# Cross-attention by pairs of heads in place of groups of four, with the maxima split on VectorE and turned by TensorE

### What does this kernel compute?

```python
scores = jnp.einsum('bhqd,bhkd->bhqk', Q, K) * scale
dist = (query_pos[:, :, None] - key_pos[:, None, :]).astype(scores.dtype)
bias = -_slopes(NUM_HEADS)[None, :, None, None] * dist[:, None, :, :]
scores = jnp.where(mask[:, None, :, :] == 0, -jnp.inf, scores + bias)
m = jnp.max(scores, axis=-1, keepdims=True)
e = jnp.exp(scores - m)
attn = e / (1.0 + jnp.sum(e, axis=-1, keepdims=True))
out = jnp.einsum('bhqk,bhkd->bhqd', attn, V)
out = out.transpose(0, 2, 1, 3).reshape(b, q_len, DIM)
return out @ W_o.T
```

### What does the change do?

The unit of the attention becomes a pair of heads, eight in all. Maxima (8 a pair) and transposes (one item a pair) form one ring over the two PSUM buffers; 11 of its 72 items stand ahead of the first exp unit, the rest is spread over the exp units. VectorE, right behind the last maximum of a pair, guards the maxima and splits them in three bf16 parts, placed as columns 96 to 98 of zeroed 128x128 tiles. TensorE transposes four such tiles, and VectorE copies rows 96 to 98 out of PSUM into the rows of the queries. The DMAs of the rows are gone. Values are multiplied a tile of two heads at a time; a tile of the pair before and one of the present pair, which write different blocks of rows, are put side by side where both exist. The copies out of that bank are by pairs, the sums of the heads and the divisions go by group, the weights of the feed-forward part are loaded by the queue of SyncE in place of that of GpSimd, and the rows of the bias and of ones change places.

```diff
-ROWS_A = NPAIR * HD + 3
-ROWS_B = ROWS_A + 3
-ONES0 = NPAIR * HD
+MAX0 = NPAIR * HD
+BIAS0 = MAX0 + 3
+ROWS = BIAS0 + 3
+HP = 2
+U = H // HP
+PER_G = HG // HP
...
+    eng.dma_start(Kg[g][BIAS0:ROWS], scratch["kbd"][:, g * HG:(g + 1) * HG, :]).then_inc(k_ld[g], 16)
+    eng.dma_start(Kg[g][MAX0:BIAS0], io["ones"][3:6]).then_inc(k_ld[g], 16)
...
+        PB = 12
+        PT = here("PT", [P, PB, HP, CH])
+        NM = HP * LT
+        half, nmax, allm = here("half", [P, 2, NM, 2]), here("nmax", [P, NM]), here("allm", [P, NM])
+        mrest, mcols = here("mrest", [P, NM]), here("mcols", [P, NM, P])
...
+        ROW_AT = [0] * U
+        RING = U * (UA + 1)
+        RING_EARLY = UA + 3
+        RING_OVER, RING_LAST = KT * (U - 2) + 6, 4
+        PV_FIRST, PV_LAST = KT // 2, KT - KT // 2
...
+        def max_at(u, a):
+            if u == 0:
+                return a
+            return UA + (UA + 1) * (u - 1) + a + (a >= ROW_AT[u - 1])
+        def row_at(u):
+            return UA + (UA + 1) * u + ROW_AT[u]
...
+        def ring_item(k):
+            if k < UA:
+                return 0, k
+            u, i = (k - UA) // (UA + 1), (k - UA) % (UA + 1)
+            if i == ROW_AT[u]:
+                return u, None
+            return u + 1, i - (i > ROW_AT[u])
...
+        def values_at(u, t):
+            tiles = []
+            if u < U - 1:
+                if t in PV_AT:
+                    c = PV_AT.index(t)
+                    if u:
+                        tiles.append((u - 1, PV_FIRST + c))
+                    if c:
+                        tiles.append((u, c - 1))
+                return tiles
+            if t < PV_LAST:
+                tiles.append((u - 1, PV_FIRST + t))
+            if t >= 3:
+                tiles.append((u, t - 3))
+            if t == KT - 1:
+                tiles += [(u, KT - 3), (u, KT - 2), (u, KT - 1)]
+            return tiles
+        PV_AT = (1, 3, 5, 7, 9, 11, 12)
+        pv_rank, pv_count = {}, 0
+        for u in range(U):
+            for t in range(KT):
+                for tile in values_at(u, t):
+                    pv_count += 1
...
+        pt_slot, pt_after, held = {}, {}, [0] * PB
+        for j in range(KT * U):
+            i = held.index(min(held))
+            pt_slot[j], pt_after[j], held[i] = i, held[i], pv_rank[divmod(j, KT)]
...
+        def rows_of(u):
+            lo = HP * 2 * HD * (u % PER_G)
+            return slice(lo, lo + HP * 2 * HD)
...
+        def row_parts(eng, u):
+            at, new = 8 * u, nmax[:]
+            eng.wait_ge(s["m_step"], at + 1)
+            eng.tensor_scalar(allm[:], new, MASKED / 2, 3e38, ALU.is_gt, ALU.mult).then_inc(s["m_step"], 1)
+            eng.wait_ge(s["m_step"], at + 2)
+            eng.tensor_tensor(allm[:], allm[:], allm[:], ALU.mult).then_inc(s["m_step"], 1)
+            eng.wait_ge(s["m_step"], at + 3)
+            eng.tensor_tensor(new, new, allm[:], ALU.add).then_inc(s["m_step"], 1)
+            eng.wait_ge(s["m_step"], at + 4)
+            if u:
+                eng.wait_ge(s["a_done"], row_at(u - 1) + 1)
+            eng.tensor_copy(mcols[:, :, MAX0:MAX0 + 1].bitcast(BF16)[:, :, 1], new).then_inc(s["m_step"], 1)
+            eng.wait_ge(s["m_step"], at + 5)
+            eng.tensor_tensor(mrest[:], new, mcols[:, :, MAX0], ALU.subtract).then_inc(s["m_step"], 1)
+            eng.wait_ge(s["m_step"], at + 6)
+            eng.tensor_copy(mcols[:, :, MAX0 + 1:MAX0 + 2].bitcast(BF16)[:, :, 1], mrest[:]).then_inc(s["m_step"], 1)
+            eng.wait_ge(s["m_step"], at + 7)
+            eng.tensor_tensor(mcols[:, :, MAX0 + 2], mrest[:], mcols[:, :, MAX0 + 1], ALU.subtract).then_inc(
+                s["m_step"], 1)
...
-                    sp.dma_start(Qg[g][ONES0:ROWS_A], io["ones"][:, 0:HG, 0:CH]).then_inc(q_ld[g], 16)
...
+                    sp.dma_start(Qg[g][MAX0:ROWS], io["ones"][:, 0:HG, 0:CH]).then_inc(q_ld[g], 16)
...
-                load_m(0)
                 load_keys(sp, io, Kg, k_ld, scratch, 2)
                 sp.wait_ge(s["v_in"], KT)
+                sp.dma_start(keep["sel"][:], io["sel"]).then_inc(keep["sel_loaded"], 16)
                 load_keys(sp, io, Kg, k_ld, scratch, 3)
-                sp.dma_start(keep["sel"][:], io["sel"]).then_inc(keep["sel_loaded"], 16)
-                for g in range(1, G):
-                    load_m(g)
+                load_ffn(nc, sp, io, keep)
...
+                    rows = rows_of(u)
+                    act.wait_ge(s["pv_done"], pv_rank[u, KT - 1])
+                    act.activation(X[rows, u // PER_G, :], pX[rows], ACT.Identity,
+                                   bias=keep["sel"][rows, P:P + 1]).then_inc(s["x_out"], 1)
...
+                for u in range(U):
                     for t in range(KT):
-                        for hp in range(HP):
...
+                        j = KT * u + t
+                        act.wait_ge(s["b_done"], j + 1)
+                        if pt_after[j]:
+                            act.wait_ge(s["pv_done"], pt_after[j])
+                        act.activation(PT[0:krows(t), pt_slot[j]], pB[j % NBANK][0:krows(t)], ACT.Exp).then_inc(
+                            s["p_done"], 1)
+                        if t == 1 and u > 1:
+                            x_from_psum(u - 2)
+                        if t == PV_LAST + 1 and u == U - 1:
+                            x_from_psum(u - 1)
+                x_from_psum(U - 1)
...
                 pool.dma_start(MB[:], scratch["zeros"].rearrange("t p n -> p t n")).then_inc(s["mask_loaded"], 16)
-                pool.wait_ge(k_ld[3], 16 * (NPAIR + 2))
-                load_ffn(nc, pool, io, keep)
+                pool.memset(mcols[:], 0.0).then_inc(s["row_set"], 1)
                 pool.memset(onerow[:], 1.0).then_inc(s["row_set"], 1)
+                pool.wait_ge(s["row_set"], 2)
...
+                def max_unit(k, u, a, masked):
+                    g, hh, t, hf = u // PER_G, heads(u).start + a // (2 * LT), a // 2 % LT, a % 2
+                    if a == 0 and u % PER_G == 0:
                         pe.wait_ge(q_ld[g], 16 * (len(RUNS) + 1))
                         pe.wait_ge(k_ld[g], 16 * (NPAIR + 2))
-                    if UA * g + a >= 2:
-                        pe.wait_ge(s["a_max"], UA * g + a - 1)
                     for j in range(2):
                         lo = MSTEP * (2 * hf + j)
-                        out = pA[a % 2][:, j, 0:MW]
-                        mm = pe.matmul(out, Qg[g][0:ROWS_A, hh, t * P:(t + 1) * P], Kg[g][0:ROWS_A, hh, lo:lo + MW],
+                        out = pA[k % 2][:, j, 0:MW]
+                        mm = pe.matmul(out, Qg[g][:, hh, t * P:(t + 1) * P], Kg[g][:, hh, lo:lo + MW],
                                        start=True, stop=not masked)
                         if masked:
                             mm = pe.matmul(out, negI[:], MB[:, t, lo:lo + MW], start=False, stop=True)
                     mm.then_inc(s["a_done"], 1)
...
+                def max_rows(k, u):
+                    pe.wait_ge(s["m_step"], 8 * (u + 1))
+                    for i in range(NM):
+                        mm = pe.transpose(pA[k % 2][:, 0, i * P:(i + 1) * P], mcols[:, i, :], keep["ident"][:])
+                    mm.then_inc(s["a_done"], 1)
+                def ring(k, masked):
+                    u, a = ring_item(k)
+                    if k >= 2:
+                        pe.wait_ge(s["a_max"], k - 1)
+                    if a is None:
+                        max_rows(k, u)
+                    else:
+                        max_unit(k, u, a, masked)
+                def exp_unit(u, t, masked):
+                    g, j = u // PER_G, KT * u + t
+                    if t == 0:
+                        pe.wait_ge(s["a_max"], row_at(u) + 1)
                         pe.wait_ge(s["v_out"], KT)
-                    if i >= NBANK:
...
+                    if j >= NBANK:
+                        pe.wait_ge(s["p_done"], j - NBANK + 1)
+                    for e in range(HP):
+                        hh = heads(u).start + e
+                        out = pB[j % NBANK][0:krows(t), e, :]
                         mm = pe.matmul(out, Kg[g][:, hh, t * P:t * P + krows(t)], Qg[g][:, hh, :], start=True,
                                        stop=not masked)
                         if masked:
                                                start=False, stop=(qt == LT - 1))
                     mm.then_inc(s["b_done"], 1)
-                def head_sums(groups):
...
+                def head_sum(g):
+                    if g == 0:
+                        pe.wait_ge(keep["sel_loaded"], 16)
+                    if g >= 2:
+                        pe.wait_ge(s["den_inv"], g - 1)
+                    pe.wait_ge(s["x_out"], PER_G * (g + 1))
+                    pe.matmul(heads_sum[g], keep["sel"][:, 0:P], X[:, g, :], start=True, stop=True).then_inc(
+                        s["sums_in"], 1)
                 def out_proj(g):
                     for t in range(LT):
```

(193 more changed lines are left out.)

59 lines of the change are left out of this document (2 added, 57 removed).

### What did one profiled run look like?

One profiled execution on the slowest core, in us unless ns is written; L12 is line 12 of the kernel. 1 busy time (PEld: TensorE's weight loads), 2 busy tenths in 40 slices (PEclk: granted clock), 3 DMA queues, 4 the chain that ended last, 5 costly groups with the idle time before them and its releaser, 6 DMA issues.

```text
span 461.2 us, 7068 instructions; the slowest of 8 cores (453.8 to 461.2 us)
## 1 busy us (share of the span) xinstructions
PE 402.4 (87%) x2681; PEld 243.3 (53%) x2681; DVE 365.7 (79%) x429; ACT 319.3 (69%) x471; POOL 174.2 (38%) x104
## 2 busy tenths in 40 slices
PE   4989978953699999999999999999758899998895
PEld 2544434532666666566656666688413344544454
DVE  1795999987888999999999999973598968762334
ACT  2559999689897979797887979604013566776633
POOL 0010098754785466666666666700000072000000
PEclk9999999779599999999999999999776999998959
DMA  6594300715360011201030202994307862000000
GB/s 167 132 265 128 85 0 0 103 35 73 25 131 0 2 15 34 43 4 47 2 46 1 47 1 52 173 144 78 76 0 112 116 163 87 2 3 0 1 1 27
DMA packets 19858, 27.93 MB, mean 61 GB/s; under 512 B 7109, under 2 KB 14613, under 8 KB 19414
## 3 DMA queue, kind: packets, MB, share of 16 engines
q1 hardware_dynamic: 17486, 23.72, 26.6%
q0 software_dynamic: 1136, 3.58, 3.4%
q10 hardware_dynamic: 1200, 0.14, 0.2%
HBM read 23.28 MB, written 4.12 MB: 59 GB/s over the span
## 4 chain that ended last, share of the span: by engine, by line
PE 43%; DVE 20%; ACT 15%; issue 14%; DMA 5%; POOL 2%; SPq 1%; DVEq 0%; ACTq 0%; POOLq 0%
PE tiled_ps L1395 8%; DVE weighted L1671 7%; PE pv_ps L1516 6%; PE exp_ps L1485 5%; PE max_ps L1461 4%; DVE half L1712 4%; PE sum_ps L1412 4%; PE out_ps L1433 3%; DVE h L1694 3%; PE in_ps L296 2%; DMA scratch_kd<-kpart 2%; DVE conv_even L732 2%; DMA w_in<-in_WinT 2%; PE h_ps L1426 1%; ACT duT L504 1%
## 5 line engine op out<-in xcount | busy, mean ns | idle before, releaser
L1671 DVE TENSOR_TENSOR weighted<-tiled_ps,duT 128x1024 f32<-128x1024 f32 x112 | 129.9, 1209 | 7.1 <-PE tiled_ps L1395 6.9
L1395 PEld LDWEIGHTS tiled_ps<-ident,decay 128*128 128x128 f32 x888 | 97.3, 142 | 47.4 <-ACT decay L1243 32.8
L1243 ACT ACTIVATE decay<-S,A 128x896 f32<-128x896 f32 x120 | 114.4, 1033 | 2.1 <-DVE duT L855 2.1
L1395 PE MATMUL tiled_ps<-ident,decay 128*128 128x128 f32 x888 | 111.3, 277 | 0.4 <-DVE duT L855 0.4
L1285 ACT ACTIVATE PT<-exp_ps 128x512 f32<-128x512 f32 (+1 forms) x104 | 55.7, 599 | 41.9 <-PE exp_ps L1485 41.9
L1712 DVE TENSOR_REDUCE half<-max_ps 128x1 f32<-128x802 f32 x64 | 60.2, 986 | 18.9 <-PE max_ps L1461 18.5
L1412 PE MATMUL sum_ps<-weighted,Bm 128*2 128x512 f32 x448 | 58.3, 592 | 4.4 <-DVE weighted L1671 4.4
L1327 POOL TENSOR_TENSOR hC<-h,C_spread 128x512 f32<-128x512 f32 x26 | 30.9, 1188 | 56.2 <-DVE h L1694 56.2
L1461 PE MATMUL max_ps<-Kg,Qg 99*128 99x401 bf16 x128 | 36.9, 380 | 10.2 <-DVE half L1712 5.2
L1694 DVE TENSOR_TENSOR_SCAN h<-dA,dBu 128x514 f32<-128x514 f32 x32 | 44.3, 1388 | 1.0
L1316 POOL TENSOR_TENSOR dBu<-du_own,B_spread 128x1024 f32<-128x1024 f32 x16 | 38.3, 2394 | 1.8 <-DMA B_spread<-scratch_bcd 1.8
(11 more groups left out here) (204 smaller groups left out, 578.4 us busy)
## 6 DMA issues: line engine op xcount, KB each, us to landing
Kg<-scratch_kd SPq DMA_DIRECT2D x24, 200.1 KB
scratch_kd<-kpart SPq DMA_DIRECT2D x6, 384.0 KB, 7.3
B_spread<-scratch_bcd SPq DMA_DIRECT2D x8, 256.0 KB, 5.3
xT<-in_xT_before SPq DMA_DIRECT2D x4, 451.0 KB, 8.8
C_spread<-scratch_bcd SPq DMA_DIRECT2D x7, 256.0 KB, 4.9
mask_first<-in_mask SPq DMA_DIRECT2D x1, 1601.0 KB, 12.0
ctx<-in_ctxT SPq DMA_DIRECT2D x3, 512.0 KB, 10.9
pos_all<-in_kpos SPq DMA_DIRECT2D x1, 800.5 KB, 9.6
```

Source lines behind the costliest of these rows:

```text
L1243: act.activation(E[:, q % EB, d, :], S[:, d, p * SW:(p + 1) * SW], ACT.Exp, scale=A[:, d, n:n + 1]).then_inc(s["exp_done"], 1)
L1395: mm = pe.transpose(tiled[p % TB][:, j, d * P:(d + 1) * P], E[:, (SPANS * n + b * SPANS // NB) % EB, d, at:at + P], keep["ident"][:])
L1671: dve.tensor_tensor(W[:, p % WB], tiled[p % TB][:], duT[:, 2 * i:2 * i + 2, :], ALU.mult).then_inc(s["mult_done"], 1)
```

### How long did it take before?

| | us |
|---|---|
| median of 3 runs | 461.72 (460.28 to 464.31) |
| profiled execution, its own time | 463.2 |
| its span, slowest core | 461.2 (the cores: 453.8 to 461.2) |
| TensorE busy | 402.4 (87%) |
| VectorE busy | 365.7 (79%) |
| ScalarE busy | 319.3 (69%) |
| maxima on VectorE (L1712) | 64 of 986 ns |
| exp on ScalarE (L1285) | 104 of 599 ns |
| chain that ended last: values L1516, exp scores L1485, max scores L1461, maxima L1712 | 6%, 5%, 4%, 4% of the span |

### What happened to the run time?

Slower: a run takes 3.9% more time than it did.

| | before | changed |
|---|---|---|
| median | 461.0 us (460.23 to 464.31, 4 runs) | 482.42 us (475.26 to 482.64, 4 runs) |
| profiled execution, slowest core | 461.2 us | 480.5 us |
| first maximum of the attention to the last sum of heads | 325.1 to 436.8 us | 322.4 to 455.6 us |
| first exp unit behind the first maximum | 23.7 us | 12.5 us |
| first exp unit to the last sum of heads | 88.1 us | 120.7 us |

The changed kernel is slower, 1.0387 of the time before (95% interval 1.0309 to 1.0465). Some runs fell in a slower state of the chip, in which the cores of a die show a lower clock; all ratios and intervals here leave them out, which is why this ratio is smaller than that of the two medians.

The account below looks back on a forecast made before the run. TensorE's time behind the start was taken as the bound: 88.5 us of work and 10 of stalls, together 98.5 to 103, put the sums +1 to +5 us later, less 1 for the clock: 463.5 us, range 455 to 471.

Parts of the forecast that it names:

- The clock: Behind the start of exp: 1 us taken off for a clock that falls less, since TensorE's pause is shorter.
- The stop: In front of the transposes of six pairs: TensorE stalls 1.7 us each while VectorE splits, 10 us together.
- The work of TensorE: Behind the start: exp units 28, maxima 19, value slots 32, transposes 4.5, sums and projections 5, together 88.5 us, before 74.5.
- value slot: In TensorE's values: one tile of four heads or two tiles of two, 0.5 us each; 64 slots instead of 52.
- the first and the last pair have no partner: In the values of these pairs: the reason for 64 slots (32 us) where there were 52 (26 us).
- The start: From the first maxima to the first exp unit: exp starts near 338.9 instead of 348.8, 10 us earlier.

### Why was the prediction wrong?

The prediction was 463.5 us with a range of 455 to 471; the kernel took 482.4. Slower by over 1% had the largest of the three chances, 0.36 against 0.34 for the same time, and the forecast itself lay within 1% of before: that the kernel became slower was hardly foreseen, and by how much not at all.

Two terms are used below. The stretch is the time from the first exp unit to the last sum of heads. A cycle is the time from the transposes of one pair to those of the next. Where nothing else is said, figures from traces are those of the slowest core.

**The main cause.** TensorE comes to the transposes of a pair before VectorE has the pair's maxima split (guarded and cut in three bf16 parts), stands still, and then works for a while at half its clock. On the slowest core both happen for six of the eight pairs, once in each cycle of 15.0 us. With the same matmuls in another order, the transposes two maxima later, the cycle took 11.6 us and the kernel 465.6 us, 1.0065 of before, where the change as made has 1.0387.

**The clock: the step that failed.** The prediction took 1 us off its sum, for a clock that falls less because the pause at the start becomes shorter. It took each of the six stops for idle time alone and priced everything behind it at full clock. Behind the stop that ends at 374.2 us the trace has a granted clock of 0.50, the lower level of 1.2 GHz, for 5.3 us, with TensorE busy all of that time, and 0.87 in the mean of the stretch, where before it was 0.96. With 12 useless matmuls in each wait, the order and the dependencies unchanged, the clock stayed at 1.00, the cycle fell from 15.0 to 13.0 us, and the kernel took 472.0 us, 1.0200 of before. Cycles of the changed kernel that happened to keep the full clock on other cores took 12.7 to 13.1 us, the same as with the useless matmuls. The Trainium skill, page "TensorE: Matmul & The Clock Gate", section "HAM oscillation — how this bites in real kernels", tells of a kernel whose tiles each start at the low clock because a DMA wait stands between them, and advises an order of the work that keeps TensorE busy. Here a like pattern comes from a wait for VectorE, and the runs agree: both the fill of the wait and the new order brought the full clock back.

**The stop: right in kind, too short.** The prediction gave the stop 1.7 us, six times, 10 us in all; its own figures, 0.93 and 1.6 us less 1 us that other work covers, give 1.5. In the trace the six stops are 1.8 to 2.7 us, 13.3 together, and a seventh, of 3.1 us, stands at the start. At the one that ends at 374.2 us TensorE ran out of work 0.2 us after VectorE had begun to reduce the last maximum, so next to nothing was covered. With the transposes two maxima later 5.0 us of the 13.3 were left, 8.3 less, and the six cycles were 8.4 us shorter than those with the waits filled: what went of the stops went of the time.

**The work of TensorE: right in kind, about 6 us too small.** Exp units, maxima, values, transposes and sums were put at 88.5 us together. With the transposes moved and the clock at 0.99, TensorE was busy for 94.6 us of its stretch of 100.4. A value slot (four or eight matmuls with the values, side by side) takes 0.57 us when it is issued alone and not the 0.50 taken from the rows of before, where two went together; over 64 slots that is 4.5 us. The same way of counting gave 74.5 us for the kernel before, where the trace has TensorE busy for 79.8 us of the stretch, so it was too low there as well. That the first and the last pair have no partner costs little beside that: with 11 of their value tiles that stand alone cut to an eighth of the columns, the end became 2.2 us shorter and the kernel's time stayed the same within its interval.

**The start: right.** Exp was foreseen 10 us earlier; it began 12.5 us behind the first maximum, and 23.7 before, 11.2 us earlier. It is paid back fully.

**The sum.** The stretch grew from 88.1 to 120.7 us, by 32.6. Of these 12.6 went when the waits were filled (108.1 us, the clock), 0.5 of them at the start. Another 7.7 went when the transposes were moved (100.4 us): 8.4 in the six cycles, less 0.7 at the start, where the first stop was filled in the one kernel and not in the other. And 12.3 stay. The last part has no run of its own that divides it: the maxima that were done ahead of the first exp unit before and now fall behind it, the value slots, 28 transposes and the 5.0 us of waits that were left are all in it. It is about what the earlier start gives, so that pairs with these shorter waits come out at 1.0065. Put beside the forecast of 98.5 to 103 us less 1, whose upper 4.5 us had no term of their own: the clock was put at -1 and cost 12.6, the stops at 10 and lasted 13.3, the work at 88.5 and took about 94.6.

The shares are those of single executions; the changed kernel's took 482.31 us, and another of its runs 475.26. In the execution of 482.31 us the six cycles together were 89.8 us on the slowest core and 82.6 on another one, whose clock fell in three of them only, against 77.8 us with the waits filled. So what the clock costs varies from core to core and from run to run. By the ratios to before, over several runs, the filled waits give back 1.9% of the time, 8.6 us, and the new order another 1.35%, 6.2 us.

### What carries over to other kernels?

When a short chain on another engine is put directly between two pieces of TensorE's work, count the stop in full, and count besides the time behind it that may run at half clock, which counts as busy and is in no list of waits. Look at the granted clock in windows right behind each stop, on the slowest core, before pricing the work there by rows at full clock. The cure is to give TensorE independent work for the length of the chain, here two more maxima, which nearly sufficed; a fill of useless matmuls is a quick way to learn how much of a loss is the clock.

### What was not expected of the hardware?

Stops of 1.8 to 2.7 us between stretches in which TensorE was busy were enough for a granted clock of 0.50 over 3 to 7 us, six times in a row on the slowest core; with TensorE kept busy, the same order of work took 2.0 us less a cycle. But the same stops, of the same length, left the clock at 0.97 or more in 22 of the 42 cycles of the other seven cores, and no run here tells which stop brings the fall. And a value slot takes 0.57 us with eight matmuls, four blocks of rows side by side, and 0.56 with four matmuls and two blocks, where two slots of eight in a row took 1.00 us before; no run here tells why. The slot of four, from the chain of waits of the changed kernel:

```profile
437.08 0.56 PE pv_ps L1604 x4
```
